# Building all 16 low one-hot rows on ScalarE from distances and a Relu

### What does this kernel compute?

```python
s0 = jnp.einsum('bshq,eq->bshe', _l2norm(q0), _l2norm(keys0))
s1 = jnp.einsum('bshq,eq->bshe', _l2norm(q1), _l2norm(keys1))
sc0, ix0 = jax.lax.top_k(s0, K)
sc1, ix1 = jax.lax.top_k(s1, K)
cs = (sc0[..., :, None] + sc1[..., None, :]).reshape(b, s, H, K * K)
ci = (ix0[..., :, None] + ix1[..., None, :]).reshape(b, s, H, K * K)
fs, pos = jax.lax.top_k(cs, K)
fi = jnp.take_along_axis(ci, pos, axis=-1)
w = jax.nn.softmax(fs, axis=-1)
inner = jnp.einsum('bsd,bshkd->bshk', hidden_states, expert_down[fi])
act = jax.nn.gelu(inner, approximate=False)
out = jnp.einsum('bshk,bshko->bso', act * w, expert_up[fi])
```

### Which lines change?

VectorE no longer compares the low digits. ScalarE makes, for each of the 16 values n, one row of distances |low digit - n| (16 activations with Abs and a bias column that holds -n, 128x128 in bf16), and then ohl = Relu(1 - distance) in the same two halves as the copies before. The distances stand behind the squares and ahead of the Gelu in odd slots that have a query, and right before the low rows in all others. The table `lo_iota` of the comparison is gone; 16 columns `lo_minus` are set at the start. VectorE's wait for the earlier low rows (`ohl`) and ScalarE's for the earlier comparison (`ohlb`) are gone.

```diff
+    LD = 0
...
-        lo_iota = sb("lo_iota", [P, LO, P], BF16)
+        lo_minus = sb("lo_minus", [P, LO])
...
-        ohlb = sb("ohlb", [P, LO, P], BF16)
+        lo_far = sb("lo_far", [P, LO - LD, P], BF16)
...
-            G.iota(lo_iota[:, :, :], [[1, LO], [0, P]], 0, 0,
-                   allow_small_or_imprecise_dtypes=True).then_inc(pc, 1)
...
+            for n in range(LD, LO):
+                V.memset(lo_minus[:, n:n + 1], -float(n))
...
                     dv.wait_ge(S["sctp"], ts)
-                    dv.wait_ge(S["ohl"], 2 * ts)
                     for n in range(HI):
...
-                if sc_on:
-                    V.tensor_tensor(ohlb[:, :, :], lo_t[:, :].unsqueeze(1).broadcast_to([P, LO, P]),
-                                    lo_iota[:, :, :], ALU.is_equal).then_inc(S["ohlb"], 1)
...
+            def low_distances(ts):
+                ac.wait_ge(S["t3"], ts + 1)
+                for n in range(LD, LO):
+                    last = C.activation(lo_far[:, n - LD, :], lo_t[:, :], ACT.Abs, bias=lo_minus[:, n:n + 1])
+                last.then_inc(S["far"], 1)
+
             def low_rows(ts):
-                ac.wait_ge(S["ohlb"], ts + 1)
+                ac.wait_ge(S["far"], ts + 1)
                 ac.wait_ge(S["sctp"], ts)
                 for n in range(2):
-                    copy(by_half(ohl, n), by_half(ohlb, n)).then_inc(S["ohl"], 1)
+                    C.activation(by_half(ohl[:, LD:LO, :], n), by_half(lo_far[:, :, :], n), ACT.Relu,
+                                 bias=1.0, scale=-1.0).then_inc(S["ohl"], 1)
...
-                    ac.wait_ge(S["ohlb"], ts)
...
                 if q_on:
                     query_squares(t0)
+                if sc_on and q_on and k == 1:
+                    low_distances(ts)
                 if q_on and k == 1:
                     gates(t0)
...
                 if sc_on and (k == 0 or not q_on):
+                    low_distances(ts)
                     low_rows(ts)
                 if att and k == 0:
                     att_exp(b)
```

More of the change, by code:

```diff
@@ L221, in tower_program @@
             "key", "first", "lt", "mask", "second", "base", "based", "rel", "cand", "clamp", "wfirst", "wlt", "wmask", "wsecond",
-            "dec", "wexp", "hl", "wsum", "wrec", "wn", "t3p", "t3", "ohlb", "ohl", "ohw", "sctp", "sct",
+            "dec", "wexp", "hl", "wsum", "wrec", "wn", "t3p", "t3", "far", "ohl", "ohw", "sctp", "sct",
             "act", "actTp", "actT", "mix", "res")}
@@ L250, in by_half @@
         def by_half(rows_of, n):
-            return rows_of[:, :, :].rearrange("p l (g s m) -> p (l g) s m", g=GRP, s=2)[:, :, n, :]
+            return rows_of.rearrange("p l (g s m) -> p (l g) s m", g=GRP, s=2)[:, :, n, :]
         def triples(on):
```

### What does the profiler show before the change?

How to read it: one execution, slowest core, us unless ns; L and a number is a source line. 1 busy time by engine, 2 the same in 40 slices (tenths; PEclk the granted TensorE clock), 3 DMA queues, 4 the chain that set the end, 5 groups by cost and what they waited for, 6 DMA issues and landing times.

```text
span 421.7 us, 8296 instructions
## 1 busy us (share of the span) xinstructions
PE 281.2 (67%) x2641; PEld 213.9 (51%) x2641; DVE 327.0 (78%) x1452; ACT 180.1 (43%) x392; POOL 278.6 (66%) x316
## 2 busy tenths in 40 slices
PE   1978785876576786678667877787678564642351
PEld 0555553554455575556555655475556453532340
DVE  1884226586879979998999899989987989999830
ACT  1032135244345554555455554555455444542430
POOL 4665167487838785878488849884978588774400
PEclk9995585666588859987998898759887886665675
DMA  6210000000000001100110011001100110100111
GB/s 118 60 26 25 0 2 1 2 2 0 2 1 14 0 2 20 19 3 2 19 19 0 0 19 19 0 0 19 19 0 0 21 19 1 20 5 16 19 20 25
DMA packets 25361, 5.86 MB, mean 14 GB/s; under 512 B 19445, under 2 KB 24822, under 8 KB 25335
## 3 DMA queue, kind: packets, MB, share of 16 engines
q1 hardware_dynamic: 23988, 4.10, 5.5%
q0 software_dynamic: 512, 1.05, 1.0%
q10 hardware_dynamic: 834, 0.40, 0.4%
HBM read 3.44 MB, written 2.10 MB: 13 GB/s over the span
## 4 chain that ended last, share of the span: by engine, by line
DVE 36%; PE 25%; POOL 13%; ACT 12%; issue 10%; DMA 2%; DVEq 0%; POOLq 0%; ACTq 0%
DVE best L640 5%; ACT ohl L1218 3%; DVE key L710 3%; POOL q_rs L370 3%; DVE win L672 3%; PE pQ L1048 3%; PE pS L1053 2%; DVE win L679 2%; POOL keym L404 2%; POOL q L374 2%; PE pT L1035 2%; PE pB L1019 2%; DVE ohlb L762 2%; DVE ohw L754 2%; ACT L1283 2%
## 5 line engine op out<-in xcount | busy, mean ns | idle before, releaser
L1035 PE MATMUL pT<-ohl,ohw 128*32 128x64 f32 x1024 | 49.9, 375 | 37.4 <-ACT ohl L1218 37.4
L1035 PEld LDWEIGHTS pT<-ohl,ohw 128*32 128x32 f32 x1024 | 44.7, 178 | 41.7 <-issue 28.1
L404 POOL TENSOR_TENSOR keym<-key,keylt 128x1024 f32<-128x1024 f32 x16 | 37.6, 2351 | 34.4 <-DVE keylt L649 34.4
L391 POOL TENSOR_TENSOR q_rn<-q_ss,mhalf_c 128x16 f32<-128x16 f32 x16 | 47.0, 2934 | 6.5 <-DVE q_ss L700 6.5
L1218 ACT ACTIVATE ohl<-ohlb 128x1024 f32<-128x1024 bf16 x32 | 31.9, 1045 | 32.4 <-DVE ohlb L762 32.4
L374 POOL TENSOR_TENSOR q<-q_r,b_sb 128x512 f32<-128x512 f32 x16 | 23.2, 1449 | 26.7 <-DVE q_r L705 26.7
L370 POOL TENSOR_TENSOR q_rs<-q_ss,mhalf_c 128x8 f32<-128x8 f32 x16 | 30.1, 1882 | 12.0 <-DVE q_ss L694 12.0
L645 DVE MAX8 best<-keym 128x8 f32<-128x64 f32 x256 | 35.3, 210 | 2.4 <-POOL keym L404 2.4
L1077 PE MATMUL pS<-kb,q_nT 64*128 64x128 f32 x256 | 28.5, 387 | 12.0 <-DVE q_r L705 8.9
L640 DVE MAX8 best<-key 128x8 f32<-128x64 f32 x256 | 33.9, 209 | 0.0
L356 POOL TENSOR_TENSOR cand<-rel 128x128 int32<-128x128 int32 (+4 forms) x80 | 32.3, 437 | 1.3
(11 more groups left out here) (197 smaller groups left out, 757.3 us busy)
## 6 DMA issues: line engine op xcount, KB each, us to landing
scratch<-sct SPq DMA_DIRECT2D x64, 16.0 KB, 1.9
wacc<-scratch SPq DMA_DIRECT2D x16, 64.0 KB, 1.8
out_dram<-res SPq DMA_DIRECT2D x16, 64.0 KB, 1.6
wqT_sb<-ffn_wqT_dram ACTq DMA_DIRECT2D x1, 256.0 KB
wx_sb<-wx_dram SPq DMA_DIRECT2D x1, 256.0 KB
h_all<-tok_dram,ids_sb POOLq DMA_INDIRECT x16, 2.6
wout_sb<-woutT_dram SPq DMA_DIRECT2D x1, 256.0 KB
wfxT_sb<-wfxT_dram SPq DMA_DIRECT2D x1, 256.0 KB
```

The lines of the kernel that those rows point to most:

```text
L391: G.tensor_tensor(q_rn[:, :], q_ss2[:, :], mhalf_c[:, :], ALU.pow).then_inc(F["rn"], 1)
L404: G.tensor_tensor(keym[:, :, :], key[:, :, :], keylt[:, :, :], ALU.mult).then_inc(S["mask"], 1)
L1035: last = T.matmul(pT[32 * j:32 * j + 32, c * GRP * LO:(c + 1) * GRP * LO], ohw[:, :, first:P:P // GRP], ohl[:, :, first:P:P // GRP].rearra ...
```

### How long did it take before?

| | |
|---|---|
| median of three runs | 424.86 us (424.42 to 426.35) |
| the profiled execution: time, span | 423.5 us, 421.7 us |
| granted TensorE clock, mean | 0.771 |
| VectorE (DVE) busy | 327.0 us, 78% |
| TensorE matmul (PE) busy | 281.2 us, 67% |
| GpSimd (POOL) busy | 278.6 us, 66% |
| ScalarE (ACT) busy | 180.1 us, 43% |

### What did the forecast say?

The prediction took chains through ScalarE's in-order queue to set the end of attention slots, though VectorE is busiest. It summed 424.9 + 12 + 7.5 + 3 to about 447 us and predicted 446 us, range 434 to 456.

### Faster or slower?

New time over old: 1.0685, so slower.

The changed kernel takes 452.43 us (median of four, 452.2 to 454.32) against 425.54 us for the kernel before (median of four, 424.42 to 426.35): about 27 us more, 6.3% by these two medians. The ratio taken over the fast runs of both kernels is 1.0685 (95% interval 1.0637 to 1.0734), so the change makes the kernel 6 to 7% slower. The profiled execution of the changed kernel was the longest of its four (454.32 us, span 452.5 us); its span is 30.8 us above that of before. The granted TensorE clock was much the same, 0.784 on the mean against 0.771, so a lower clock is not what made the kernel slower.

A forecast was written before the change was run, and what follows sets the result against it.

The forecast's parts named there:

- VectorE is busiest, but its saved time is no gain where a chain through ScalarE ends last: Attention slots: chains through ScalarE's in-order queue set the end; VectorE's saved 1.35 us a slot only lengthens its wait in odd ones.
- Price of a distance: ScalarE, every slot: one distance starts every 0.26 us, as read from four squares, so sixteen take about 4.1 us.
- Odd slots: Five odd attention slots: distances before the Gelu table load, 1.72 us idle there, delay the attention chain 2.4 us; +12 us.
- Even slots: Five even attention slots: attention exponential 1.5 us late on ScalarE, scatter and scores on TensorE as much later; +7.5 us.
- Slots without attention and the last tile: Last tile: 4.1 us of distances against 2.71 us idle before low rows, +1.4 us; some 3 us over slots without attention.
- A Relu row costs what a copy did: ScalarE's low rows: the two Relus should cost what the two copies did.
- The rival, a distance every 0.16 us hidden in even slots, 422 us: bf16 SBUF reads: distances 2.6 us in all, VectorE keeps about 1 us in even slots, about 422 us; chance of faster 0.03.

### Why was the prediction right, with its terms too small?

The main cause: the 16 distances put 4.7 us of work a slot into ScalarE's in-order queue, ahead of instructions that the slot's end waits for, and ScalarE had less idle time than that at these places (1.72 us ahead of the Gelu's table load in an odd slot, 2.65 us ahead of the low rows in an even one). Two numbers show it. With the distances added and VectorE's comparison still in place, its output unused, the kernel took 455.59 us, 31.5 us more than the kernel before beside it (424.09 us). And with the same 16 instructions made shorter (306 ns each, not 394 ns, by a bias given as a number) the kernel took 432.75 us, 19.7 us less than the changed kernel's 452.43 us.

- *VectorE is busiest, but its saved time is no gain where a chain through ScalarE ends last.* Right in odd slots, and for the kernel as a whole it depends on what else is there. The kernel before was measured at 424.09 us beside the runs that follow. With the comparison taken away and nothing given to ScalarE (a kernel without the low one-hot rows) the time was 412.49 us, so the saving was worth 11.6 us by itself: nothing in the five odd attention slots, 4.5 us in the five even ones and about 8 us in the rest. With the distances in place it was worth about 3 us: the changed kernel with the comparison put back, unused, took 455.59 us. The comparison then ran inside waits of VectorE, which are 5.31 us in an odd slot and 4.05 us in an even one in the changed kernel.
- *Price of a distance, 0.26 us from start to start, 4.1 us for 16.* This was the term that was too small. It was read from squares (368 ns for one), which also have a bias column, but which read f32 from PSUM and write f32. A distance reads and writes bf16 in SBUF and takes 394 ns; which of these differences makes it longer was not tried. 16 distances take 4.78 us, so one starts every (4.78 - 0.39) / 15 = 0.29 us. The Trainium skill, page "ScalarE: Activation LUTs", section "What ACT_TABLE_LOAD costs", says that an activation with a bias by pointer takes about 280 ns + 0.833 ns per element, one with immediates 186 ns + 0.833 ns per element, and that neighbours overlap by about 93 ns. By that page an estimate for 128 elements is 387 ns, one every 0.29 us, and 293 ns, one every 0.20 us; the traces agree: 394 ns at 0.29 us with the bias column, and 306 ns at (3.31 - 0.31) / 15 = 0.20 us with the bias as a number.
- *Odd slots: the Gelu's table load some 2.4 us later, and the attention chain with it, 12 us over five slots.* The mechanism is what the trace shows: squares to table load grew from 2.87 to 5.81 us, by 2.94 us. That is the 4.66 us from the end of the last square to the table load, all of it distances, less the 1.72 us of old idle time. Five such slots grew by 15.3 us. With the distances in odd slots alone the kernel took 441.49 us, and its odd slots grew by 16.9 us, its even ones by 1.3 us.
- *Even slots: the attention's exponential and the scatter 1.5 us later, 7.5 us over five.* Right in kind: the exponential came 2.0 us later, and so did the scatter on TensorE. That is again the distances less the idle time of 2.65 us that they filled. The five slots grew by 11.4 us.
- *Slots without attention and the last tile, 3 us.* Measured 2.5 us from the sixth even slot on, but as the balance of two larger terms: taking the comparison away alone gave about 8 us there, and the distances took back that and 2.5 us more. The forecast had worked out 1.4 us for the last tile, where 2.71 us of idle time stood against 4.1 us of distances, and put "some 3 us" on all these slots without a sum; that this came so near is in part luck.
- *A Relu row costs what a copy did.* Right: 1046 against 1045 ns.
- *The rival, a distance every 0.16 us hidden in even slots, 422 us.* It did not occur; even with a bias given as a number a distance starts only every 0.20 us, and that kernel is still 2% slower than the kernel before (95% interval 1.2% to 2.7%).

The forecast of 446 us (21 us more; its own terms add up to 447.4 us) lay 6 us below the measured 452.43 us. In the two profiled executions the terms 12 + 7.5 + 3 = 22.5 us were really 15.3 + 11.4 + 2.5 = 29.2 us. These two executions lie 30.8 us apart in span, and the medians 26.9 us: that of the changed kernel was 1.9 us above its median, that of the kernel before 2.0 us below. In the two slots read, the table load and the exponential came some 0.5 us later than forecast, because 16 distances were priced that much too low; over ten attention slots that is about 5 us of the 6.7 us. The rest, mostly in even slots, was not traced.

### What carries over to other kernels?

Work moved from the busiest engine is priced by the receiver's idle time at the place where it is put, and by what stands behind it in the receiver's queue: here ScalarE was busy 43% of the span and yet had only 1.72 us free ahead of the Gelu's table load and 2.65 us ahead of the low rows. No run put the distances at another place in ScalarE's order, so whether one would have been cheaper is open. One wide instruction of VectorE (128x2048 in 1.35 us) became 16 narrow ones (4.7 us). More than half of that is an estimated cost of having 16 instructions: the two Relus go over the same 2048 columns in 2.0 us. Give a bias as a number where it is one, which alone took an instruction from 394 ns to 306 ns and the kernel from 452.43 us to 432.75 us.

The Trainium skill, page "ScalarE: Activation LUTs", section "Rules for kernel authors", advises VectorE rather than ScalarE for relu, max, min, add and mul. The work moved here, a comparison that became Abs and Relu, is of a like kind, and 1.35 us on VectorE against 4.7 us on ScalarE for the distances alone point the same way.

### What did the runs show of the hardware that was not expected?

With the bias of the 16 distances given as a number, a shorter queue on ScalarE gave back 9.5 us in the five even attention slots but only 5.2 us in the five odd ones, though 1.5 us came off both kinds. In the odd slot read here the missing part lies behind the attention's mix, where TensorE multiplies it for the output (`pB`): up to there the two kernels keep the same pace from the table load on (11.46 and 11.45 us). Stretches of the same work, by window (us, busy time of PE, PEld, DVE, ACT and POOL, granted clock), of the changed kernel and then of the one with the bias as a number:

```profile
250.00:262.00 12.00, 10.57 (x123) 8.47 (x124) 10.31 (x53) 6.42 (x15) 9.45 (x14) 0.84 0.03 3
```

```profile
239.00:251.00 12.00, 10.84 (x122) 8.79 (x123) 9.78 (x47) 6.10 (x14) 9.66 (x14) 0.63 0.01 1
```

And TensorE's first matmuls of the attention's output there, in the same order:

```profile
254.46 0.71 PE L1016 MATMUL pB<-a_p,a_swT 128*128 128x128 f32 x4 [0.83 <-ACT a_p L1215]
```

```profile
243.07 1.22 PE L1016 MATMUL pB<-a_p,a_swT 128*128 128x128 f32 x4 [0.83 <-ACT a_p L1215]
```

At a granted clock of 0.63, so for a good part at the lower of the two levels (1.2 GHz), the four matmuls take 1.22 us and not 0.71 us, and two such groups stand between the attention's mix and the residual sum that VectorE waits for. Over the two groups alone the granted clock was 1.00, so 2.4 GHz, in the changed kernel (1.27 us from the first start to the last end) and 0.50, so 1.2 GHz, with the bias as a number (2.29 us). In the five odd attention slots that also have a scatter, every one of these kernels shows one of these two times. The long one stands in one of five in the changed kernel, in two of five in the kernel before, in four of five with the distances in odd slots alone, and in all five with the bias as a number. So four more slots had 1.0 us more each, where 2.3 us are missing in all.

In the 12 us before, TensorE had been busy 7.55 us at a granted clock of 0.80; in the changed kernel it had been busy 7.22 us of 13 at 0.76. Why the clock had fallen in the one and not in the other is not shown, and that it is the whole of the missing part was not tried.
